# Swapping the order of two ways behind a branch in an attention kernel

## The edit

The condition is inverted and the two ways change places, on all five engines. The work of each way is the same; a jump is now needed to come to the way for one block, and none at the end of it.

```diff
             eng.wait_ge(s_one_block, 1)
             found = eng.value_load(one_block[0:1, 0:1], min_val=0, max_val=1)
-            with eng.If(found != 0):
+            with eng.If(found == 0):
+                rest(GROUPS)
+            with eng.Else():
                 rest(1)
-            with eng.Else():
-                rest(GROUPS)
```

## What the kernel has to compute

```python
# per batch: q = x (256x256), k = v = ctx (256x256), 16 heads of 16
qs, ks_, vs = heads(q @ wq), heads(k @ wk), heads(v @ wv)
scores = einsum('bhqd,bhkd->bhqk', qs, ks_) / sqrt(16)
scores = where(mask[:, None], -inf, scores)      # True: key left out
attn = einsum('bhqk,bhkd->bhqd', softmax(scores), vs)
out = attn @ wo + q
return (out - mean(out)) / sqrt(var(out) + 1e-5) * gamma + beta
```

## The kernel as it stood

| what | us |
|---|---|
| median of 3 runs | 65.14 (65.04 to 65.46) |
| the profiled execution | 65.45 |
| its span, slowest core | 63.5 |
| spans of the 8 cores | 62.3 to 63.5 |
| busy: PE, DVE, ACT, POOL | 52.5, 47.5, 40.4, 36.6 |

### One profiled run, no edit

How to read it: one execution, slowest core, us unless ns; L and a number is a source line. 1 busy time by engine, 2 the same in 40 slices (tenths; PEclk the granted TensorE clock), 3 DMA queues, 4 the chain that set the end, 5 groups by cost and what they waited for, 6 DMA issues and landing times.

```text
span 63.5 us, 1233 instructions; the slowest of 8 cores (62.3 to 63.5 us)
## 1 busy us (share of the span) xinstructions
PE 52.5 (83%) x381; PEld 41.4 (65%) x381; DVE 47.5 (75%) x107; ACT 40.4 (64%) x86; POOL 36.6 (58%) x58
## 2 busy tenths in 40 slices
PE   2999995599999999999996999899999999930000
PEld 2787983487997698596793795794976966600000
DVE  3688269975932999999999499599797799988000
ACT  4990063701968999999999999996669745300000
POOL 4778564999996009980019991381671898484000
PEclk9999999999999999999999999999999999998555
DMA  0686999999720000000000000002002002222500
GB/s 0 159 133 191 312 307 313 281 312 299 148 63 10 0 0 0 0 0 0 5 0 5 10 0 0 0 5 81 1 0 88 5 1 82 82 93 88 163 23 4
DMA packets 3772, 5.19 MB, mean 82 GB/s; under 512 B 432, under 2 KB 2224, under 8 KB 3760
## 3 DMA queue, kind: packets, MB, share of 16 engines
q1 hardware_dynamic: 3760, 5.05, 27.8%
HBM read 4.00 MB, written 1.05 MB: 79 GB/s over the span
## 4 chain that ended last, share of the span: by engine, by line
PE 53%; ACT 21%; DVE 11%; issue 6%; POOL 1%; DVEq 0%; POOLq 0%; ACTq 0%
PE sc L893 11%; PE sc L757 9%; PE p_w L919 8%; ACT probs L500 5%; PE sc L819 4%; PE p_v L935 4%; ACT q_mask L456 3%; PE p_w L769 3%; PE p_q L935 3%; ACT q_max L490 3%; PE p_v L793 3%; PE p_q L793 3%; ACT guess L510 2%; DVE k_hi L609 2%; ACT q_mask L435 2%
## 5 line engine op out<-in xcount | busy, mean ns | idle before, releaser
L313 POOL TENSOR_TENSOR k_hi<-kT_hi,head_rows 64x512 fp32r<-64x512 f32 x7 | 7.5, 1071 | 9.7 <-PE sc L893 8.2
L635 DVE TENSOR_REDUCE row_max<-sc 128x16 f32<-128x1024 f32 x7 | 8.6, 1225 | 1.8 <-PE sc L819 1.7
L500 ACT ACTIVATE probs<-sc 128x512 f32<-128x512 f32 x16 | 9.1, 592 | 1.2 <-PE sc L893 0.9
L313 POOL TENSOR_TENSOR k_lo<-kT_lo,head_rows 64x512 fp32r<-64x512 f32 x8 | 8.5, 1058 | 1.5 <-DVE kT_lo L588 1.0
L490 ACT ACTIVATE q_max<-sc 64x256 fp32r<-64x256 f32 x16 | 6.1, 379 | 4.4 <-PE sc L860 4.2
L757 PE MATMUL sc<-neg_max 128*128 128x256 f32 x16 | 6.5, 580 | 1.3 <-DVE neg_max L567 1.3
L819 PEld LDWEIGHTS sc<-k_hi,q_mask 128*128 128x128 f32 x32 | 4.3, 188 | 4.2 <-issue 2.7
L819 PE MATMUL sc<-k_hi,q_mask 128*128 128x256 f32 x32 | 5.8, 305 | 1.2 <-DVE q_mask L621 1.0
L359 POOL TENSOR_TENSOR rstd<-var_eps,neg_half 128x1 f32<-128x1 f32 x6 | 3.3, 551 | 6.0 <-DVE var_eps L685 5.8
L893 PE MATMUL sc<-q_mask,k_hi 128*128 128x256 f32 x32 | 6.7, 292 | 0.0
L893 PE MATMUL sc<-q_max,k_lo 128*128 128x256 f32 x32 | 6.4, 283 | 0.0
(11 more groups left out here) (88 smaller groups left out, 119.6 us busy)
## 6 DMA issues: line engine op xcount, KB each, us to landing
xT<-x_t SPq DMA_DIRECT2D x4, 256.0 KB, 6.3
x_in<-x SPq DMA_DIRECT2D x4, 256.0 KB, 7.6
out<-y SPq DMA_DIRECT2D x8, 128.0 KB, 2.5
cT<-ctx_t SPq DMA_DIRECT2D x2, 128.0 KB, 4.3
wk_sb<-wk SPq DMA_DIRECT2D x1, 256.0 KB, 4.2
wq_sb<-wq SPq DMA_DIRECT2D x1, 256.0 KB, 5.6
wv_sb<-wv SPq DMA_DIRECT2D x1, 256.0 KB, 6.5
wo_sb<-wo SPq DMA_DIRECT2D x1, 256.0 KB, 7.0
```

The costliest lines, as they stand in the source:

```text
L313: return pool.tensor_tensor(to, kT[r, :, b % PB, :].bitcast(F32).unsqueeze(2).to_broadcast([r.stop - r.start, NG, HH, BK]), head_rows[r, : ...
L500: last = act.activation(probs[u % 2][:, half * 2:half * 2 + 2, :], sc[u % 2][:, half, :].rearrange("p (c s) -> p c s", c=2), ACT.Exp, scal ...
L635: dve.tensor_reduce(row_max[u % 2][:, kb, :], sc[u % 2][:, :, :].rearrange("p h (r c) -> p (h r) c", c=BK), AX.X, ALU.max).then_inc(s_max_ ...
```

## Expected

The prediction took the chain through TensorE's projections and turn as the bound, with TensorE busy 39.0 of 40 us afterwards. It summed 65.1 + 2.0 (entry fetch) + 0.3 (clock) - 0.3 (exit) = 67.1 us, range 65.4 to 69.2 us.

## Timing with the edit

Change in run time: +12.4%.

The kernel takes 73.12 us (median of 4 runs, 73.04 to 73.28), against 65.26 us for the kernel before (4 runs): a ratio of 1.124, 95% interval 1.119 to 1.130, slower by 7.86 us. The range of the prediction ended at 69.2 us.

A forecast was written before the change was run, and what follows sets the result against it.

The forecast's parts named there:

- The code must be fetched after the flag, on the path: At the branch on entry, 14 us: the far target is not fetched in sequence, so its fetch delays the chain, +2.0 us.
- The size of the fetch: At the entry: a packet of instructions about 1.2 us, with request and loaded queues 3 us from the flag.
- Which engines: After the flag: TensorE and VectorE both go on near 17.2 us instead of 15.2, +2.0 us, little won back.
- The clock, put at 0.3 us: TensorE after the stall: its idle time may cost some clock, +0.3 us.
- The exit, put at -0.3 us: End of kernel: the jump goes, but the last y's store has to land anyway, so only -0.3 us.
- the rival of the prediction: Entry fetch hides behind queued projections, costing 0.3 us; 1 us of tail goes: 64.4 us; faster by over 1% given 0.10.

## Afterwards

### Why the direction was right and the size was wrong

The main cause: after the change each engine's code for the way taken lies behind the long way, has to be fetched once the flag is known, and VectorE and TensorE go on only 6 to 9 us later. With the long way left out and the new order kept, the kernel took 63.5 us instead of 73.12 us. That difference of 9.6 us is the whole price of distance at the entry. The kernel before had the long way standing second, and without it took some 2.2 us less. The two orders with the long way left out differ by 0.5 us (63.50 against 63.02 us), of which the trace shows 0.14 us at the branch. So 9.6 - 2.2 + 0.5 gives the 7.9 us of the change.

The medians over the eight cores, of the two profiled executions, add up like this:

| stretch, us | before | after | change |
|---|---|---|---|
| start to flag written | 13.79 | 13.40 | -0.4 |
| flag to first turn of neg_max on TensorE | 1.32 | 7.75 | +6.4 |
| first to second turn | 4.85 | 6.61 | +1.75 |
| second turn to last y | 38.77 | 39.47 | +0.7 |
| last y to end of span | 4.01 | 2.31 | -1.7 |

This is +6.8 us. The first line lies within the scatter: on single cores the flag is written at 13.3 to 14.1 us before and at 12.8 to 14.1 us after. The slowest core sets the time, and the stall differs from core to core (6.3 to 9.3 us to the turn, where all but one took 1.32 us before). The slowest span is 1.4 us above the median span after and 0.6 us before, which makes the slowest span about 7.6 us longer.

- *The code must be fetched after the flag, on the path.* Right. VectorE's idle time behind the branch went from 1.02 to 7.24 us, with no other engine named, TensorE's branch instruction took 6.87 instead of 0.085 us, and the first instruction packets moved at 15.8 to 19.2 us, where none had moved before 19.65 us. The Trainium skill ("Runtime: NRT & Kernel Launch", Instruction fetch mechanics) says that a taken branch to a target outside of the pages at hand forces a fetch before execution goes on; the trace agrees, with 6.25 us after the branch instruction.
- *The size of the fetch.* This step failed. I took a packet's 1.2 us, added a guess for request and queue, and said 3 us from the flag to the restart, a term of +2.0 us. It measured +6.4 us. (The row I used gives 1.3 us for a packet of the larger kind, and 0.4 us for one of the smaller kind.) The time of the transfer is the small part. With the data queue empty at the branch (1.25 MB of loads moved behind it), VectorE still restarted 4.0 to 4.4 us after the flag; with the loads ahead of it 5.9 to 9.0 us. In the profile of the kernel before, the queues stood at 100.5% ahead of the branch, and in the changed kernel they were still at 75.8% from 15 to 19 us. I should have read when they empty (the last load ends at 18.0 to 20.6 us before and at 17.5 to 20.4 us after) and reckoned with a fetch slowed until about then. That alone would not have been enough, as 4 us remain with empty queues.
- *Which engines.* Right that TensorE and VectorE both wait, and more strictly than I said: with the new order on VectorE alone the kernel took 73.65 us, on TensorE alone 72.67 us. One engine of a tight chain is enough. In the changed kernel TensorE's own branch ended last on six of the eight cores; on the slowest it ended at 21.82 us, and neg_max at 21.47 us. The projections queued on TensorE hid only its first 1.5 us.
- *The clock, put at 0.3 us.* Mis-sized. TensorE stood idle for 6.34 us and came back at a granted clock of 0.55, half the full level of 2.4 GHz for most of that stretch, until 28.5 us. The stretch between the first two turns of neg_max took 6.61 instead of 4.85 us. With the loads moved behind the branch, one core kept a granted clock of 1.00, and there the same stretch took 4.95 us, so nearly all of the 1.75 us is the clock. The Trainium skill ("TensorE: Matmul & The Clock Gate", Part 1) has an idle TensorE fall to half rate and return only after sustained work; the trace agrees with both.
- *The exit, put at -0.3 us.* Mis-sized, and the rival of the prediction (1 us of the tail goes) came nearer. I reasoned that the last store has to land anyway. But the fetches were lengthening the wait for that very store: the last store landed 1.8 instead of 4.1 us after its issue on the slowest core, SyncE's total wait for the stores fell from 3.7 to 1.4 us, and the tail from 4.01 to 2.31 us. Leaving the long way out in the old order gave the same 1.7 us in the tail.
- *The last 0.7 us before the last y* was in nobody's account. It is there whenever all five engines have the far jump on entry, and not with VectorE or TensorE alone or with the long way gone. From the second to the eighth turn of neg_max the stretches agree within 0.01 us; from the eighth turn to the last y it takes 12.47 instead of 11.77 us. It arises there in the timing between GpSimd, ScalarE and VectorE; which of them starts it is open.

### What to carry to other kernels

In a kernel with a data-dependent branch, the way that is taken belongs right behind the branch on every engine of the chain, and a jump over long code is best put where its engine has nothing left to do on the path. Price such a jump in microseconds (here 4 us with idle DMA queues, up to 9 with loads in them), add the clock that TensorE loses in the meantime, and read from the profile when the data queue empties, not how long an instruction packet takes. Work put on an engine ahead of a far jump does not cover the jump if the flag is read only behind that work. A long way that is never taken costs time even when it stands second: here some 2.2 us, 1.7 us of it at the exit.

### What the runs showed that I had not expected

- A far jump is dear even for an engine with little code: VectorE has only 107 instructions of work in the whole profiled run, against TensorE's 381 matmuls, and its jump alone made the kernel 8.4 us slower (73.65 against 65.24 us).
- A fetch with no loads in its way: with the loads moved behind the branch, the flag is written at 13.57 us on core 3, the first packets of instructions move at 15.3 to 15.5 us and take 0.4 to 1.1 us each, and neg_max starts at 17.54 us, 1.0 us after the last of them has ended. Most of the price is time before and after the packets.
- The fetches for an exit jump, which no engine needs for its work, delayed the last store: it landed 4.1 us after its issue instead of 1.8 us. Most of this is TensorE's jump: with its exit jump alone gone, the store took 2.0 to 2.6 us and the tail 2.8 instead of 4.0 us.
- Keeping TensorE busy ahead of a far jump made things worse (75.25 against 73.12 us), because it read the flag 4.7 us late.
